# GpSimd work of a state-space scan: products and scan inputs in operations of two halves or of one

**Profile.** One profiled execution on the slowest core, in us unless ns is written; L12 is line 12 of the kernel. 1 busy time (PEld: TensorE's weight loads), 2 busy tenths in 40 slices (PEclk: granted clock), 3 DMA queues, 4 the chain that ended last, 5 costly groups with the idle time before them and its releaser, 6 DMA issues. The chain is left out here.

```text
span 23555.7 us, 309328 instructions
## 1 busy us (share of the span) xinstructions
PE 20731.8 (88%) x65258; PEld 7147.5 (30%) x65258; DVE 21398.5 (91%) x14692; ACT 16864.0 (72%) x33153; POOL 21054.7 (89%) x11431
## 2 busy tenths in 40 slices
PE   9999978888888888888888888888888888888888
PEld 4444422222222222222222222222222222222223
DVE  6666679999999999999999999999999999999994
ACT  5555557777777777777777777777777777777775
POOL 4555569999999999999999999999999999999994
PEclk9999988888888888888888888888888888888888
DMA  1000047777777777777777777777777777777774
GB/s 35 25 28 25 29 99 154 155 153 155 153 155 153 155 153 154 151 153 153 153 154 154 156 152 156 153 155 153 155 153 154 154 154 154 153 151 153 153 153 132
DMA packets 2053038, 3205.52 MB, mean 136 GB/s; under 512 B 318984, under 2 KB 2044104, under 8 KB 2044240
## 3 DMA queue, kind: packets, MB, share of 16 engines
q1 hardware_dynamic: 2050896, 3182.72, 62.2%
HBM read 1402.39 MB, written 131.24 MB: 65 GB/s over the span
## 5 line engine op out<-in xcount | busy, mean ns | idle before, releaser
L1328 DVE TENSOR_TENSOR_SCAN hb<-ex,hb 128x898 f32<-128x898 f32 x7168 | 14184.6, 2012 | 423.3 <-ACT ex L1086 414.9
L1280 POOL TENSOR_TENSOR prod<-hb,wb 128x896 f32<-128x896 f32 x7168 | 13879.0, 1954 | 736.2 <-DVE hb L1328 344.5
L1086 ACT ACTIVATE ex<-wb,A 128x448 f32<-128x448 f32 x14340 | 8545.2, 629 | 3870.6 <-DVE hb L1328 3801.8
L1293 POOL TENSOR_TENSOR hb<-wb 128x896 f32<-128x896 f32 x2688 | 5607.6, 2086 | 0.0
L909 PE MATMUL y_ps<-prod,sum_n 128*32 128x448 f32 x28704 | 3675.6, 589 | 1585.0 <-POOL prod L1280 1571.0
L1338 DVE TENSOR_TENSOR hb<-wb,d_ps 128x1792 f32<-128x1792 f32 (+1 forms) x2689 | 4526.3, 1683 | 36.7 <-PE d_ps L894 34.4
L894 PE MATMUL d_ps<-bcs,sel_b 32*128 32x448 f32 x5378 | 3066.3, 652 | 695.4 <-DVE hb L1338 665.0
L612 POOL TENSOR_TENSOR acc<-acc,ring 128x448 f32<-128x448 f32 (+1 forms) x1288 | 1483.2, 1152 | 636.3 <-ACT ring L554 591.8
L909 PEld LDWEIGHTS y_ps<-prod,sum_n 128*32 128x32 f32 x28704 | 590.9, 110 | 4461.4 <-POOL prod L1280 2883.8
L894 PEld LDWEIGHTS d_ps<-bcs,sel_b 32*128 32x128 f32 x5378 | 867.5, 201 | 2819.8 <-DVE hb L1338 2066.8
L926 PE MATMUL s_ps<-dq,ident 128*128 128x448 f32 x1796 | 1473.3, 919 | 0.0
(11 more groups left out here) (173 smaller groups left out, 23059.8 us busy)
## 6 DMA issues: line engine op xcount, KB each, us to landing
wb<-st SPq DMA_DIRECT2D x14368, 112.0 KB, 2.3
wb<-scratch_bc SPq DMA_DIRECT2D x3588, 336.0 KB, 5.8
scratch_bc<-bcs SPq DMA_DIRECT2D x898, 56.0 KB, 6.7
xc_pad<-scratch_xn SPq DMA_DIRECT2D x34, 841.0 KB, 10.2
xc_pad<-scratch_xn SPq DMA_DIRECT2D x34, 840.8 KB, 13.4
xg<-in_x SPq DMA_DIRECT2D x9, 3136.0 KB, 10.3
scratch_xn<-xnp SPq DMA_DIRECT2D x58, 464.0 KB, 3.4
xs<-scratch_xn SPq DMA_DIRECT2D x231, 116.0 KB, 2.6
```

What stands on the lines that cost most here:

```text
L1086: ins = act.activation(ex[:, s % 2, 512 * i + 63 * (1 - i):512 * i + 63 * (1 - i) + CH], wb[:, T.par(off), DL + g, :], ACT.Exp, scale=A[:, ...
L1280: pool.tensor_tensor(prod[:, s % 4, :, :], state(k)[:, g:g + 2, :], wb[:, T.par(), CN + k:CN + k + 1, :].to_broadcast([P, 2, CH]), ALU.mult)\
L1293: pool.tensor_tensor(state(k)[:, g:g + 2, :], wb[:, T.par(), DU + g:DU + g + 2, :], wb[:, T.par(), b:b + 1, :].to_broadcast([P, 2, CH]), A ...
L1328: dve.tensor_tensor_scan(o, a, o, 0.0, ALU.mult, ALU.add).then_inc(h_s, 1)
```

**Timings so far.**

| | us |
|---|---|
| median of 3 runs | 23555.1 |
| lowest, highest | 23543.45, 23559.18 |
| profiled execution | 23557.52 |
| its span | 23555.7 |
| busy: VectorE (DVE) | 21398.5 (91%) |
| busy: GpSimd (POOL) | 21054.7 (89%) |
| busy: TensorE (PE) | 20731.8 (88%) |
| busy: ScalarE (ACT) | 16864.0 (72%) |
| mean granted TensorE clock | 0.886 |

**Reference program.**

```python
def _ss2d(x, ...):                       # for each of 4 branches of 64 channels, 8 images
    ...                                  # in projection, 3x3 depthwise convolution, silu
    xs = jnp.stack([x0, x1, x0[..., ::-1], x1[..., ::-1]], 1)      # K = 4 directions, L = 3136
    dbl = jnp.einsum('bkdl,kcd->bkcl', xs, x_proj_W)
    dts, Bmat, Cmat = jnp.split(dbl, [R, R + N], axis=2)           # N = 16 states
    delta = jax.nn.softplus(jnp.einsum('bkrl,kdr->bkdl', dts, dt_W) + dt_b[None, :, :, None])
    A = -jnp.exp(A_logs).reshape(K, Di, N)                         # Di = 128
    def step(h, inp):
        d, u, Bv, Cv = inp
        dA = jnp.exp(d[..., None] * A)
        h = h * dA + (d * u)[..., None] * Bv[:, :, None, :]
        return (h, jnp.einsum('bkdn,bkn->bkd', h, Cv))
    _, ys = jax.lax.scan(step, h0, (d_t, u_t, B_t, C_t))
    ...                                  # + xs * Ds, sum of the directions, layer norm, out_W
```

**Change tried.** The product of a group by C becomes one GpSimd operation over 4 x 448 columns, issued when both halves of the group are scanned, in place of one operation for each half: four products in a turn and not eight. The `prod` buffer keeps its size, as two slots of a whole group. The scan input of group 3 becomes one operation of 4 x 448 columns and not two, so that two are left with that of the second half of group 2. GpSimd's order in a turn becomes input 2, product 0, input 3, product 1, product 2, product 3; it was product, input, product, input, product, input and five products, by halves. The semaphores count groups where they counted halves.

```diff
--- before.py
+++ after.py
@@ -209,11 +209,11 @@
             ld_bc = [sem("ld_bc0"), sem("ld_bc1")]
             bb_mm = rated("bb_mm", NK - 1)
             dv_s = rated("dv_s", NK - 1)
-            dp_s = rated("dp_s", 3)
+            dp_s = rated("dp_s", 2)
             e_s = rated("e_s", PAIRS)
             h_s = rated("h_s", PAIRS)
             cy_s = rated("cy_s", NK)
-            p_s = rated("p_s", PAIRS)
+            p_s = rated("p_s", NK)
             y_mm = sem("y_mm")
             yev = sem("yev")
             z_mm = rated("z_mm", 1)
@@ -708,7 +708,7 @@
             yc = sb("yc", [P, L], scope=s)
             wb = sb("wb", [P, 2, 2 * NG + NK + 2, CH], scope=s)
             hb = sb("hb", [P, NK, NG * TW + 1], scope=s)
-            prod = sb("prod", [P, 4, 2, CH], scope=s)
+            prod = sb("prod", [P, 2, NG, CH], scope=s)
             st = sb("st", [P, 2, CH], scope=s)
             bcs = sb("bcs", [2 * N, 2, CH], scope=s)
             da = sb("da", [P, CH], scope=s)
@@ -832,7 +832,7 @@
                     sp.wait_ge(dt_u, done(1, T.t(off)))
                     if off == 2:
                         sp.wait_ge(dv_s, done(NK - 1, T.t(), NK - 2))
-                        sp.wait_ge(dp_s, done(3, T.t(), 2))
+                        sp.wait_ge(dp_s, done(2, T.t(), 1))
                         sp.wait_ge(e_s, done(PAIRS, T.t(), PAIRS - 1))
                     for j in range(NJ):
                         for g in range(NG):
@@ -845,8 +845,8 @@
                     p = T.par(off)
                     sp.wait_ge(bc_store, 16 * T.t(off) + 16)
                     if off == 1:
-                        sp.wait_ge(p_s, done(PAIRS, T.t(-1), PAIRS - 1))
-                        sp.wait_ge(dp_s, done(3, T.t(-1), 2))
+                        sp.wait_ge(p_s, done(NK, T.t(-1), NK - 1))
+                        sp.wait_ge(dp_s, done(2, T.t(-1), 1))
                     for j in range(NJ):
                         src = bc_dram[p:p + 1].rearrange("o (k j) l -> o j k l", j=NJ)[:, j, NK - 2:, :]
                         sp.dma_start(wb[j * DG:(j + 1) * DG, p, BL:CN + NK, :],
@@ -896,7 +896,7 @@
 
                 def sum_states(T, off, k):
 
-                    pe.wait_ge(p_s, done(PAIRS, T.t(off), 2 * k + 1))
+                    pe.wait_ge(p_s, done(NK, T.t(off), k))
                     if k == 0:
                         pe.wait_ge(yev, done(1, T.t(off - 1)))
                         passing(pe, "pe")
@@ -907,7 +907,7 @@
                             pe.matmul(y, ident[:], past, start=True, stop=False)
                     for g in range(NG):
                         mm = pe.matmul(y_ps[g * DG:(g + 1) * DG, 0:CH], sum_n[:],
-                                       prod[:, (2 * k + g // 2) % 4, g % 2, :],
+                                       prod[:, k % 2, g, :],
                                        start=False, stop=(k == NK - 1), tile_position=(0, g * DG))
                     mm.then_inc(y_mm, 1)
 
@@ -1271,42 +1271,34 @@
 
             @block.gpsimd
             def _(pool):
-                def product(T, s):
-                    k, g = s // 2, 2 * (s % 2)
-                    pool.wait_ge(h_s, done(PAIRS, T.t(), s))
-                    pool.wait_ge(y_mm, done(NK, T.t(), s // 2 - 2))
-                    if s == 0:
+                def product(T, k):
+                    pool.wait_ge(h_s, done(PAIRS, T.t(), 2 * k + 1))
+                    pool.wait_ge(y_mm, done(NK, T.t(), k - 2))
+                    if k == 0:
                         pool.wait_ge(ld_bc[T.par()], 64 * T.half() + 64)
-                    pool.tensor_tensor(prod[:, s % 4, :, :], state(k)[:, g:g + 2, :],
-                                       wb[:, T.par(), CN + k:CN + k + 1, :].to_broadcast([P, 2, CH]), ALU.mult)\
+                    pool.tensor_tensor(prod[:, k % 2, :, :], state(k),
+                                       wb[:, T.par(), CN + k:CN + k + 1, :].to_broadcast([P, NG, CH]), ALU.mult)\
                         .then_inc(p_s, 1)
 
-                def scan_input(T, n):
-                    k, half = (5 + n) // 2, (5 + n) % 2
-                    g, b = 2 * half, BL + k - (NK - 2)
-                    if n == 0:
+                def scan_input(T, k):
+                    g, b = (2 if k == NK - 2 else 0), BL + k - (NK - 2)
+                    if k == NK - 2:
                         pool.wait_ge(ld_bc[T.par()], 64 * T.half() + 64)
                         pool.wait_ge(ld_lo[T.par()], 128 * T.half() + 128)
                         pool.wait_ge(ld_hi[T.par()], 128 * T.half() + 128)
-                    pool.wait_ge(p_s, done(PAIRS, T.t(-1), 2 * k + half))
+                    pool.wait_ge(p_s, done(NK, T.t(-1), k))
                     pool.wait_ge(cy_s, done(NK, T.t(-1), k))
-                    pool.tensor_tensor(state(k)[:, g:g + 2, :], wb[:, T.par(), DU + g:DU + g + 2, :],
-                                       wb[:, T.par(), b:b + 1, :].to_broadcast([P, 2, CH]), ALU.mult)\
+                    pool.tensor_tensor(state(k)[:, g:NG, :], wb[:, T.par(), DU + g:DU + NG, :],
+                                       wb[:, T.par(), b:b + 1, :].to_broadcast([P, NG - g, CH]), ALU.mult)\
                         .then_inc(dp_s, 1)
 
                 def body(T):
-                    v = T.u * NC + T.c
+                    scan_input(T, 2)
                     product(T, 0)
-                    scan_input(T, 0)
+                    scan_input(T, 3)
                     product(T, 1)
-                    scan_input(T, 1)
                     product(T, 2)
-                    scan_input(T, 2)
                     product(T, 3)
-                    product(T, 4)
-                    product(T, 5)
-                    product(T, 6)
-                    product(T, 7)
 
                 turns(pool, body)
 
@@ -1318,7 +1310,7 @@
                     if s < 5:
                         dve.wait_ge(dv_s, done(NK - 1, T.t(), k))
                     else:
-                        dve.wait_ge(dp_s, done(3, T.t(), s - 5))
+                        dve.wait_ge(dp_s, done(2, T.t(), k - (NK - 2)))
                     dve.wait_ge(cy_s, done(NK, T.t(-1), k))
                     at, n = 2 * TW * i, 2 * TW
                     if T.q() < 2:
@@ -1333,7 +1325,7 @@
                         dve.wait_ge(ld_lo[T.par(off)], 128 * T.half(off) + 128)
                         dve.wait_ge(ld_hi[T.par(off)], 128 * T.half(off) + 128)
                     g = NG if k < 2 else 2
-                    dve.wait_ge(p_s, done(PAIRS, T.t(off - 1), 2 * k + g // 2 - 1))
+                    dve.wait_ge(p_s, done(NK, T.t(off - 1), k))
                     dve.wait_ge(cy_s, done(NK, T.t(off - 1), k))
                     dve.tensor_tensor(state(k)[:, 0:g, :], wb[:, T.par(off), DU:DU + g, :],
                                       d_ps[:, 0:CH].rearrange("p (o l) -> p o l", o=1).to_broadcast([P, g, CH]),
@@ -1403,7 +1395,7 @@
                 dve.tensor_copy(neg_log[:], log3[0:3, 3:4].to_broadcast([3, P])).then_inc(split, 1)
                 dve.wait_ge(split, 10)
                 dve.memset(ex[:].rearrange("p i l -> p (i l)"), 0.0).then_inc(zeroed, 1)
-                dve.memset(prod[:].rearrange("p s i l -> p (s i l)"), 0.0)
+                dve.memset(prod[:].rearrange("p s g l -> p (s g l)"), 0.0)
                 dve.memset(ya[:], 0.0).then_inc(zeroed, 1)
                 dve.wait_ge(zeroed, 3)
                 with dve.Fori(0, NC) as c:
```

**Outcome.** Change in run time: +4.7%.

| | before | after |
|---|---|---|
| median us | 23550.69 | 24661.09 |
| lowest to highest us | 23543.45 to 23559.18 | 24649.29 to 24681.8 |
| runs | 4 | 4 |
| mean granted TensorE clock | 0.886 | 0.860 |

The change makes the kernel slower by 4.7%: the ratio is 1.0473, with a 95% interval of 1.046 to 1.0486. That is 1110 us, or 1.24 us for each of the 896 turns. Beside the experiments one run of the kernel before took 26487 us at a granted clock of 0.65; the ratios leave it out.

What follows compares the result with a forecast made beforehand. VectorE, nearly full, was taken to wait through ScalarE and TensorE for GpSimd's late product: 1.3 less 0.35 us is 0.95 us a turn, times 896 is 850 us more than before, so 24,400 us, range 23,650 to 24,950.

Steps and rivals of the forecast that it cites:

- VectorE is full and GpSimd's throughput is no limit: Scan stage: VectorE is nearly full, its idle time ends almost always on ScalarE; GpSimd's lateness with one product limits, not throughput.
- A joined product takes 3.6 to 3.9 us: GpSimd: a product of both halves was estimated at 3.6 to 3.9 us, against 1.95 us for one half.
- The lateness goes through TensorE's queue: Fourth group's product ends about 3.7 us after the scan, delaying TensorE's gapless work to the delta sum VectorE's multiply awaits.
- The size: 0.95 us a turn: Scan stage: 1.3 us of delay less 0.35 us gives 0.95 us a turn, times 896 is 850 us.
- 1.3 us of lateness: Fourth group's last product: 1.8 us later in the turn shown, nearer 1.3 us in turns where GpSimd lags.
- 0.35 us for slack in the chain and for TensorE's clock coming back earlier in it: TensorE's chain to VectorE's multiply: slack in some turns and an earlier clock return take 0.35 us off the delay.
- None of GpSimd's saving is on the path: GpSimd gains a few tenths of a microsecond to 1.5 us a turn from five fewer operations, none on the path.
- The rival: Chain: slack and faster clock absorb the delay, shorter GpSimd work saves 0.2 us a turn; 23,370 us; chance of faster 0.14.

**Why the prediction was right in its direction and its cause, and too small.**

The main cause of the 1110 us is that the joined product of the fourth group of states ends 3.8 us after the turn's last scan and not 2.0 us, and that TensorE, which stands waiting for it, has the sum that VectorE needs next (the delta sum) further down its queue. The delta sum so ends 1.31 us later, and VectorE's idle time grew by 1.24 us a turn. With that one product in two halves again, and all else of the change kept, the kernel took 23684 us and not 24661: 977 of 1110 us. With TensorE's projection to B and C done during the wait, and nothing of GpSimd changed, it took 23443 us.

The path, in us, as means over the turns of the scan stage from 4000 to 23000 us, worked out from the start and end times in the traces:

| kernel | last product ends after last scan | TensorE idle ahead of its sum | TensorE busy from that sum to the delta sum | idle in between | delta sum ends after last scan |
|---|---|---|---|---|---|
| before | 2.04 | 1.39 | 8.05 | 0.61 | 10.83 |
| after | 3.82 | 2.71 | 8.25 | 0.01 | 12.14 |
| after, last product in halves | 3.18 | 0.79 | 6.54 | 0.37 | 10.21 |
| before, last product alone joined | 3.83 | 2.99 | 8.80 | 0.03 | 12.71 |
| after, B and C first | 3.83 | 0.72 | 5.28 | 0.00 | 9.19 |

**VectorE is full and GpSimd's throughput is no limit.** Right. GpSimd's busy time fell by 651 us and the kernel became slower. VectorE is busy 21.49 us a turn before and after, in the middle of the scan stage; its idle time rose from 0.70 to 1.95 us.

**A joined product takes 3.6 to 3.9 us.** Right: 3.708 us against two of 1.955 us, and 3.987 us for the joined scan input against two of 2.086, about 0.2 us less by each joining.

**The lateness goes through TensorE's queue.** Right. In the turn shown TensorE sat idle for 3.85 us ahead of the late sum, where it had sat 1.88 us, and then ran without a gap to the delta sum, whose reader on VectorE waited 0.76 us, and the scan behind it 0.52 us more. The Trainium skill ("PSUM — Partial Sum Buffer", section "Engine vs sequencer instructions") says that matmuls start and complete in program order; by that rule a sum that isn't ready holds all behind it, and the trace agrees, since nothing of TensorE's runs in those 3.85 us.

**The size: 0.95 us a turn, where it was 1.24.** This is the step that was off. The time landed 261 us above the forecast of 24,400 us, within the range. The prediction took 1.3 us of lateness, less 0.35 us for slack in the chain and for TensorE's clock coming back earlier in it.
- The lateness was put too low: it is 1.78 us (3.82 less 2.04). The prediction came down to 1.3 for turns in which GpSimd lags. But in the kernel before the last half product started more than 0.3 us behind its scan in 28% of the turns only, and the joined one in none.
- What the chain took up, 0.47 us, is near the 0.35, but by luck in part, since it was made up in another way. TensorE's idle time inside the chain, 0.61 us a turn, was taken up wholly. Its matmuls in the chain took 0.20 us longer, where a gain was assumed. The clock did come back earlier: the matmuls at L928, the delta sum, took 541 ns in the mean and not 679, those of the step ahead of it (L927) 753 and not 810. But those further ahead were longer (the broadcasts of B at L894 688 ns and not 653).
- In the kernel before, the last product joined alone cost 1405 us, or 1.57 us a turn: 1.34 us more idle time of VectorE and 0.24 us more busy time. The whole change cost less, mainly because VectorE's busy time did not rise.
- The turn is 22.20 us long in that stretch and not about 22.6; no term of the sum hangs on it.
- The prediction looked at the fourth group alone. The second group's joined product holds TensorE up once the fourth's does not: with the fourth in halves, 134 us of loss were left, TensorE waited 1.67 us a turn ahead of the second group's sum and VectorE 499 us in all for the broadcast of B, where it had waited 19 us. In the whole change TensorE's wait there was 0.41 us, against 0.37 before, so this has little part in the 1110 us.

**None of GpSimd's saving is on the path.** Mostly right, but the inputs' part of the change has a gain of its own. With the joined and reordered scan inputs alone the kernel was 87 us faster than before, and in its trace two of VectorE's multiplies are shorter, by 0.25 us a turn together. In the whole change they are 0.19 us shorter. That is a part of why the whole change costs less than the last product alone.

**The rival, in which slack and clock take up the delay and the kernel ends at 23,370 us.** It did not happen: of 1.78 us they took up 0.47. It becomes almost true once TensorE has other work to do in the wait. With that order the same GpSimd changes cost 190 us.

What the runs do not settle is how much of the loss is the lateness itself and how much the clock that falls in the wait. The reordering of TensorE moved 1.5 us of work out of the chain and took another 1.5 us off it by the clock (means over the turns). With the last product in halves, the product ended only 0.64 us earlier, and TensorE's matmuls in the chain took 1.7 us less. No run holds the clock fixed. Between the kernels before and after, the clock's part in the chain is small: 8.05 us of matmuls against 8.25.

**What to carry to other kernels.**

Joining two operations saves the fixed part of one, here 0.15 to 0.2 us, and delays the first result by the time of the second half, here 1.8 us. So for each joined operation find who waits for its result, and what stands behind that reader in its queue. Join where the reader has other work, and leave the operation at the end of a turn, for which an in-order engine stands idle, in pieces; or give that engine something to do first: moving one projection ahead of the waiting sum was worth 286 us without the change and 1218 us with it.

**What the runs showed of the hardware.**

- TensorE's clock fell after the wait for the product and stayed low in the busy stretch behind it. In the turn of the kernel after shown above the granted clock was 1.00 from 12012 to 12018 us, 0.50 (1.2 GHz) from 12021 to 12030 and 1.00 (2.4 GHz) again from 12031. The sum behind 3.85 us of idle time took 1.72 us, where the one ahead of it had taken 0.96, and the matmuls at L926 1.86 us; with the projection done in the wait, they took 1.02 us. In that kernel the turns with under 1 us of idle time ahead of the last sum (203) took 5.5 us of matmuls from there to the delta sum, those with over 3 us (506) 9.5 us. The longer wait cost little more clock than the shorter one, though: in the kernel before, 1.88 us of idle time were followed by a granted clock of 0.50 from 12048 to 12057, and the same matmuls took 8.05 us in the mean over all turns, against 8.25 in the kernel after.
- A multiply of VectorE over 128x448 with both operands in SBUF does not finish before the GpSimd operation that is running when it starts. One turn of the kernel before (start us, us; the GpSimd operation ends at 16030.09 and the multiply at 16030.57):

```profile
16027.98 2.11 POOL L1293 TENSOR_TENSOR hb<-wb 128x896 f32<-128x896 f32 x1
...
16028.84 1.73 DVE L1351 TENSOR_TENSOR xN<-xN,sg 128x448 f32<-128x448 f32 x1
```

All 217 of these multiplies in the stretch from 4000 to 23000 us end 0.48 us after that operation, and so do 215 of the 217 at `yc<-yc,yrs`; in the kernel after, all 203 of either do. Where GpSimd was idle at the start, as at the 217 of `yc<-yc,yrs` with the last product in halves, the multiply took 0.60 us, and so did 175 of the 203 of `yc<-yc,yrs` with only the last product joined, where GpSimd's operation had started just 0.01 us ahead of it. So its length depends on how much of GpSimd's operation is left when it starts: the one at `xN<-xN,sg` took 1627 ns in the mean in the kernel before, 980 ns with only GpSimd's scan inputs joined and moved, 1821 ns with only the last product joined. The multiply that reads PSUM stayed between 598 and 625 ns in those runs. The Trainium skill ("GPSIMD Engine Reference", section 1) says that GpSimd shares its SBUF interface with VectorE, with contention for VectorE instructions that have two SBUF inputs; the difference between the two kinds of multiply agrees.
